# Rotary embedding by moving partitions instead of a second projection, in two attention layers of a four-layer network

## The edit

The second projections and their weights go away. In layer 3 one VectorE job now reads the projected keys from PSUM, multiplies them by cos into `mixed`, writes the products with sin 32 partitions further in four pieces into `turned`, and adds both into `kT`. In layer 2 ScalarE copies the projection with its bias out to SBUF (`plain`), and VectorE turns it with three multiplications (two of them moved by 64 partitions) and one addition in `pro_more`. Layer 2 has four projection jobs instead of six, at steps 0, 2, 4 and 8 instead of 0, 1, 3, 4, 6 and 9, and its split of q is at steps 6 to 9 instead of 7 to 10.

```diff
 # layer 3
-        plan = [("c", 0, 2), ("k", 0, 4), ("kr", 0, 5), ("k", 2, 6), ("kr", 2, 7), ("v", 0, 8), ("h", 0, 8.5),
+        plan = [("c", 0, 2), ("k", 0, 4), ("k", 2, 6), ("v", 0, 8), ("h", 0, 8.5),
                 ("v", 4, 9), ("q", 0, 10), ("kl", 0, 11), ("q", 2, 12), ("kl", 2, 13), ("vl", 0, 14), ("vl", 4, 15)]
         epi_slots = [3, 4.5]
...
-            to, table = (mixed, cos) if kind == "k" else (turned, sin)
-            ins = nc.vector.tensor_tensor(to[:, :, :], work[:, :].rearrange("p (a b) -> p a b", a=2),
-                                          table[:, :].unsqueeze(1).to_broadcast([P, 2, SEQ]), ALU.mult)
-            if kind == "k":
-                return ins
+            rows = work[:, :].rearrange("p (a b) -> p a b", a=2)
+            if m or not (isinstance(c, int) and c == 0):
+                eng.wait_ge(S["rope"], MT * c + m)
+            nc.vector.tensor_tensor(mixed[:, :, :], rows, cos[:, :].unsqueeze(1).to_broadcast([P, 2, SEQ]), ALU.mult)
+            for at in range(0, P, 32):
+                ins = nc.vector.tensor_tensor(turned[at ^ 32:(at ^ 32) + 32, :, :], rows[at:at + 32, :, :],
+                                              sin[at:at + 32, :].unsqueeze(1).to_broadcast([32, 2, SEQ]), ALU.mult)
             ins.then_inc(S["rope"], 1)
-            eng.wait_ge(S["rope"], (MT // 2) * c + m // 2 + 1)
-            return nc.vector.tensor_tensor(kT[par][:, m:m + 2, 0:SEQ], mixed[:, :, :], turned[:, :, :], ALU.add)
+            eng.wait_ge(S["rope"], MT * c + m + 1)
+            nc.vector.tensor_tensor(kT[par][:, m:m + 2, 0:SEQ], mixed[:, :, :], turned[:, :, :], ALU.add
+                                    ).then_inc(S["rope"], 1)
+            eng.wait_ge(S["rope"], MT * c + m + 2)
+            return nc.vector.memset(keep["scratch"][:, 1:2], 0.0)
 # layer 2
-            for k in range(KT):
-                ins = nc.vector.scalar_tensor_tensor(out=to[:, k, :], in0=pro[:, k * SEQ:(k + 1) * SEQ],
-                                                     scalar=biases[at][:, k:k + 1], in1=tables[at][:, :],
-                                                     op0=ALU.add, op1=ALU.mult)
...
+            for k in range(KT):
+                ins = nc.scalar.activation(plain[which][:, k, :], pro[:, k * SEQ:(k + 1) * SEQ], ACT.Identity,
+                                           bias=biases[which][:, k:k + 1])
+            return ins
+        def pro_more(dve, j, n):
...
+            dve.wait_ge(S["pro_copied"], 4 * n + j + 1)
...
+            nc.vector.tensor_tensor(mixed[:, :, :], plain[which][:, :, :], both(cos, slice(0, P)), ALU.mult)
+            nc.vector.tensor_tensor(turned[low, :, :], plain[which][high, :, :], both(sin, high), ALU.mult)
+            nc.vector.tensor_tensor(turned[high, :, :], plain[which][low, :, :], both(sin, low), ALU.mult
+                                    ).then_inc(S["rope"], 1)
+            dve.wait_ge(S["rope"], 2 * n + (1 if which == "k" else 2))
+            wait(dve, S[which + "_split"], n)
             nc.vector.tensor_tensor(bufs["whole"][which][:, :], flat(mixed[:, :, :]), flat(turned[:, :, :]),
                                     ALU.add).then_inc(S[which + "_ready"], 1)
...
-    stacked_attention(nc, keep, S, dram, dict(name=L, dim=HD, n_pro=6, n_epi=2, make=make,
-                                              turn_job=2,
-                                              split_slots=[7, 8, 9, 10], pro_at=spread([0, 1, 3, 4, 6, 9]),
+    stacked_attention(nc, keep, S, dram, dict(name=L, dim=HD, n_pro=4, n_epi=2, make=make,
+                                              turn_job=1,
+                                              split_slots=[6, 7, 8, 9], pro_at=spread([0, 2, 4, 8]),
```

More of the change, by code:

```diff
@@ L942, in make @@
         if latents:
-            wkr = sb("wkr", [P, KT, INNER])
             gammax, betax = sb("gammax", [P, KT]), sb("betax", [P, KT])
@@ L947, in make @@
             ch, cT = sb("ch", [P, QT, D]), sb("cT", [P, KT, SEQ])
-            weights += [(wkr[:, :, :], dram[L + "wkr"].rearrange("(k p) m -> p k m", p=P)),
-                        (gammax[:, :], dram[L + "gammax"]), (betax[:, :], dram[L + "betax"]),
+            weights += [(gammax[:, :], dram[L + "gammax"]), (betax[:, :], dram[L + "betax"]),
                         (cos[:, :], dram["cos64"]), (sin[:, :], dram["sin64"])]
@@ L985, in pro_fill @@
                 return project(nc, work, wkv, cT if latents else stream[par], (m, m + 1))
-            if kind == "kr":
-                return project(nc, work, wkr, cT, (m, m + 1))
             if kind == "kl":
@@ L1059, in pro_engine @@
         def pro_engine(j):
-            return "dve" if kinds[j][0] in ("h", "c", "kr") or (latents and kinds[j][0] == "k") else "act"
+            return "dve" if kinds[j][0] in ("h", "c") or (latents and kinds[j][0] == "k") else "act"
         def score_needs(u):
@@ L1066, in score_needs @@
             return kinds_at["q", u // 4 * 2] + 1 if u % 4 == 0 else None
-        frees = {"q": "scores", "k": "scores", "kr": "scores", "kl": "scores", "v": "pv", "vl": "pv"}
+        frees = {"q": "scores", "k": "scores", "kl": "scores", "v": "pv", "vl": "pv"}
         return dict(weights=weights, norm=norm, bias=bias, gate=2, empty=empty, fills=fills,
@@ L2455, in body @@
                                 pro_copy(j, batch(i, k + 2))
+                            for j in schedule_pro(h - 1) if fns.get("pro_more") else ():
+                                fns["pro_more"](dve, j, c + 2)
                             if h in split_slots:
@@ L2483, in _ @@
                         pro_copy(j, batch(0, n))
+                        if fns.get("pro_more"):
+                            fns["pro_more"](dve, j, n)
                     for r in range(len(split_slots)):
@@ L2716, in make @@
         sb, pro, epi = bufs["sb"], bufs["pro"], bufs["epi"]
-        wq, wqr, wk, wkr, wv, wo = w = [sb(n, [P, KT, D]) for n in ("wq", "wqr", "wk", "wkr", "wv", "wo")]
+        wq, wk, wv, wo = w = [sb(n, [P, KT, D]) for n in ("wq", "wk", "wv", "wo")]
         weights = [(w[i][:, :, :], dram[L + n].rearrange("(k p) m -> p k m", p=P))
-                   for i, n in enumerate(("wq", "wqr", "wk", "wkr", "wv", "wo"))]
-        biases = [sb(n, [P, 2]) for n in ("bq", "bqr", "bk", "bkr")]
-        weights += [(b[:, :], dram[L + n]) for b, n in zip(biases, ("bq", "bqr", "bk", "bkr"))]
+                   for i, n in enumerate(("wq", "wk", "wv", "wo"))]
+        biases = {n: sb("b" + n, [P, 2]) for n in "qk"}
+        weights += [(biases[n][:, :], dram[L + "b" + n]) for n in "qk"]
         bv, bo = sb("bv", [P, D]), sb("bo", [P, D])
@@ L2729, in make @@
         turned, mixed = sb("turned", [P, KT, SEQ]), sb("mixed", [P, KT, SEQ])
+        plain = {n: sb("plain" + n, [P, KT, SEQ]) for n in "qk"}
         def pro_fill(pe, j, n, rnd, buf):
@@ L2734, in pro_fill @@
                 pe.wait_ge(S["stream"][buf], 16 * (rnd + 1))
-            if j < 2:
-                return project(nc, pro, (wk, wkr)[j], cT[buf], range(KT))
+                return project(nc, pro, wk, cT[buf], range(KT))
+            if j == 1:
+                return turn(nc, keep, pro, h)
             if j == 2:
-                return turn(nc, keep, pro, h)
-            if j < 5:
-                return project(nc, pro, (wq, wqr)[j - 3], hT, range(KT))
+                return project(nc, pro, wq, hT, range(KT))
             return project_rows(nc, pro, cT[buf], wv, 0, D)
         def pro_copy(eng, j, n, buf):
-            if j == 2:
+            if j == 1:
                 return nc.scalar.copy(flat(hT[:, :, :]), pro[:, :])
-            if j == 5:
+            if j == 3:
                 return nc.vector.tensor_tensor(
@@ L2749, in pro_copy @@
                     bv[:, :].rearrange("p (h v) -> p h v", h=H).unsqueeze(1).to_broadcast([P, QT, H, HD]), ALU.add)
-            which, rotated = ("k", j == 1) if j < 2 else ("q", j == 4)
-            at = (2 if which == "k" else 0) + rotated
-            to = turned if rotated else mixed
+            which = "k" if j == 0 else "q"
+            wait(eng, S[which + "_ready"], n)
             for k in range(KT):
-                ins = nc.vector.scalar_tensor_tensor(out=to[:, k, :], in0=pro[:, k * SEQ:(k + 1) * SEQ],
-                                                     scalar=biases[at][:, k:k + 1], in1=tables[at][:, :],
-                                                     op0=ALU.add, op1=ALU.mult)
@@ L2757, in pro_copy, with both @@
[L2757 to L2762, removed]
+                ins = nc.scalar.activation(plain[which][:, k, :], pro[:, k * SEQ:(k + 1) * SEQ], ACT.Identity,
+                                           bias=biases[which][:, k:k + 1])
+            return ins
+        def pro_more(dve, j, n):
+            if j not in (0, 2):
+                return
+            which, cos, sin = ("k", tables[2], tables[3]) if j == 0 else ("q", tables[0], tables[1])
+            dve.wait_ge(S["pro_copied"], 4 * n + j + 1)
```

(29 more changed lines are left out.)

## The computation

```python
def rotate_half(x):
    x1, x2 = jnp.split(x, 2, axis=-1)
    return jnp.concatenate([-x2, x1], axis=-1)
# layer 2
q, k, v = proj(query, Wq, bq), proj(key, Wk, bk), proj(value, Wv, bv)
q = q * cos + rotate_half(q) * sin
k = k * cos + rotate_half(k) * sin
# layer 3
k_x = k_x * cos + neg_half(k_x) * sin        # the same turn, heads of 64
sim = einsum('bhid,bhjd->bhij', q * scale, concatenate([k_x, k_l]))
```

## Baseline

| what | before |
|---|---|
| median of 3 runs | 5709.54 us (5709.49 to 5710.92) |
| profiled execution, its own time | 5698.16 us |
| its span in the trace | 5696.4 us |
| PE / DVE / ACT / POOL busy, share of the span | 74% / 52% / 36% / 27% |
| granted TensorE clock, mean | 0.873 |

### One profiled run, no edit

One profiled execution on the slowest core, in us unless ns is written; L12 is line 12 of the kernel. 1 busy time (PEld: TensorE's weight loads), 2 busy tenths in 40 slices (PEclk: granted clock), 3 DMA queues, 4 the chain that ended last, 5 costly groups with the idle time before them and its releaser, 6 DMA issues. The chain is left out here.

```text
span 5696.4 us, 85095 instructions
## 1 busy us (share of the span) xinstructions
PE 4216.9 (74%) x24860; PEld 2912.5 (51%) x24861; DVE 2973.5 (52%) x8540; ACT 2062.2 (36%) x4644; POOL 1517.3 (27%) x1650
## 2 busy tenths in 40 slices
PE   4777388836946999997555827777979999995706
PEld 2554155514734777775435715554646666663305
DVE  4665367722443555555662246664216556555586
ACT  2667034311213555553111203333114444442371
POOL 5554423231031000001774533332100000000061
PEclk7999589868978999998777969998989999997958
DMA  4443322231125000000105943332000000001001
GB/s 108 88 84 66 94 52 49 47 114 64 64 75 185 5 6 6 4 4 23 55 5 150 250 116 76 76 75 53 0 26 5 6 4 6 6 0 46 0 0 59
DMA packets 216213, 306.33 MB, mean 54 GB/s; under 512 B 36983, under 2 KB 173007, under 8 KB 207794
## 3 DMA queue, kind: packets, MB, share of 16 engines
q1 hardware_dynamic: 177970, 258.19, 17.2%
q0 software_dynamic: 27648, 36.18, 2.6%
q10 hardware_dynamic: 10368, 9.44, 0.5%
HBM read 192.44 MB, written 140.12 MB: 58 GB/s over the span
## 5 line engine op out<-in xcount | busy, mean ns | idle before, releaser
L481 DVE TENSOR_REDUCE L1nmax<-L1score 128x2 f32<-128x512 f32 x256 | 174.7, 683 | 237.7 <-PE L1score L376 237.7
L1746 POOL DMA_INDIRECT x_slots<-L1fh,L1fslot_of x256 | 255.0, 996 | 79.4 <-issue 79.1
L1047 DVE TENSOR_REDUCE L3nmax<-L3score 128x1 f32<-128x512 f32 x256 | 173.9, 680 | 163.8 <-PE L3score L373 163.8
L314 ACT COPY L3pT<-L3ptp 128x512 f32<-128x512 f32 x256 | 150.1, 586 | 281.2 <-PE L3ptp L389 281.0
L1632 PE MATMUL L3fb<-L3fdownT,x 128*128 128x256 f32 x384 | 87.6, 389 | 215.6 <-DVE x L1600 215.2
L1055 ACT ACTIVATE L1prob<-L1score,L1nmax 128x256 f32<-128x256 f32 x512 | 239.3, 478 | 13.0 <-DVE L1nmax L481 8.4
L155 POOL TENSOR_TENSOR L3rstd<-L3mv,eps 128x2 f32<-128x2 f32 x48 | 9.4, 195 | 843.7 <-DVE L3mv L188 843.7
L2407 DVE CUSTOM_DVE_ANT_0 L0masked<-L0score,L0maskrows 128x256 f32<-128x256 f32 x512 | 192.4, 420 | 68.2 <-issue 65.5
L155 POOL TENSOR_TENSOR L1rstd<-L1mv,eps 128x2 f32<-128x2 f32 x32 | 6.2, 194 | 792.8 <-DVE L1mv L188 792.8
L2412 DVE TENSOR_REDUCE L0fnmax<-L0fscore 128x2 f32<-128x512 f32 x256 | 171.5, 684 | 87.8 <-PE L0fscore L2582 86.5
L2503 ACT ACTIVATE L0fprobT<-L0ftscore 128x512 f32<-128x512 f32 x256 | 147.4, 599 | 193.2 <-PE L0ftscore L2599 192.4
(11 more groups left out here) (516 smaller groups left out, 11635.7 us busy)
## 6 DMA issues: line engine op xcount, KB each, us to landing
L1fwgu<-in_L1fwgu SPq DMA_DIRECT2D x64, 384.0 KB, 3.6
L0ks<-k_parts SPq DMA_DIRECT2D x96, 128.0 KB
L1fwd<-in_L1fwd SPq DMA_DIRECT2D x64, 192.0 KB, 3.9
L2ks<-k_parts SPq DMA_DIRECT2D x96, 128.0 KB
x_slots<-L1empty SPq DMA_DIRECT2D x8, 1344.0 KB, 15.2
L1fxs<-x_slots SPq DMA_DIRECT2D x64, 168.0 KB, 4.3
m_slots<-L0fnothing SPq DMA_DIRECT2D x9, 1024.0 KB, 11.2
moe0rows<-m_slots SPq DMA_DIRECT2D x72, 128.0 KB, 2.0
```

Source lines behind the costliest of these rows:

```text
L314: nc.scalar.copy(pT[p][:, :, :].rearrange("p a b -> p (a b)"), ptp[:, :]).then_inc(S["pT_copied"], 1)
L481: return nc.vector.tensor_reduce(nmax[:, p, :], bank[:, :].rearrange("p (t k) -> p t k", t=QT), AX.X, ALU.max, negate=True)
L1047: return nc.vector.tensor_reduce(nmax[:, p, 0:1], bank[:, :], AX.X, ALU.max, negate=True)
L1746: nc.gpsimd.indirect_dma_start(dram["x_slots"], bass.IndirectOffsetOnAxis(slot_of[par][:, t, k:k + 1], 0), h[par][:, t, :], None, bounds_c ...
```

## On the chip

New time over old: 1.0142, so slower.

The changed kernel takes 5788.91 us (median of 4 runs, 5784.54 to 5793.52) against 5709.51 us before: a ratio of 1.0142, with a 95% interval of 1.0125 to 1.0159. It is 79 us slower.

The account below looks back on a forecast made before the run. TensorE was taken to pace layer 3, and the wait for the parts of q to make layer 2's batches late. The sum was 5709.5 + 48 (layer 3) - 25 (layer 2 and heads) = 5733, rounded to 5735 us; range 5690 to 5780.

Parts of the forecast that it names:

- the 48 us: Layer 3: 3.5 + 3.0 - 3.8 = 2.7 us a batch, about 3 with delays, so 16 x 3 = 48 us lost.
- The cost of a piece: Layer 3 key job: a 32-partition piece takes as long as the full 0.69 us, so six operations take 4.15 us.
- The waits of TensorE: Layer 3: the output projection's 0.78 us wait grows by about 3.5 us; step 8's transposes wait some 3 us more.
- The work taken off TensorE: Layer 3: each batch loses two projections by `wkr`, 1.89 us each, so 3.8 us of TensorE.
- Layer 2: Its batches gain 16 x 1.2 = 19 us through an earlier row maximum, plus some 6 us for heads: 25 us gained.
- shorter heads: Counted with layer 2's gain: some 6 us gained from shorter heads with fewer weights.
- The start-up of layer 3: Ahead of layer 3's first scores: no separate term; only some 6 us gained for shorter heads with fewer weights.
- The strongest way to a faster kernel: Layer 3 even, layer 2 gains 2.7 us a batch, 43 us, and the heads: about 5660 us; chance of faster 0.22.

## Afterwards

### Why the prediction was wrong

The forecast was slower, at 5735 us, in a range of 5690 to 5780; measured were 5789 us. The direction and the mechanism were right, one term was left out and a second was put in the wrong place.

The main cause, outright: in layer 3's attention the four moved pieces of the key rotation make each key job last 4.35 us on VectorE, where its copy out of PSUM was one operation of 0.69 us. All jobs share one bank, so TensorE waits behind it, 4.53 us ahead of the output projection and 3.08 us ahead of the transposes of step 8 in a batch, and its granted clock is 0.50, which is 1.2 GHz, in the work right behind these waits. With the pieces replaced by one operation that moves nothing (the turn is left out there), layer 3's scores take 846.2 us from the first to the last in place of 942.8 us (840.7 us before the change), and the whole kernel 5694 us. Of the 102 us lost there, 50 came back when TensorE was given useless products to compute in its waits, with VectorE's work unchanged. The 52 us that stayed are near the 48 us that the prediction had for this layer; the clock is what it lacked.

- **The cost of a piece** was taken to be that of the full operation, 0.69 us, as the row length is the same. It held: 0.686 us on 32 partitions, 0.689 on 64, 0.681 on 128. The Trainium skill, in "VectorE: DVE Perf Modes", section "First, the fixed hardware budget", counts ports and ALUs per lane, with one lane for each of 128 partitions; by that a piece of 32 leaves the other lanes without work, and the equal times agree with it.
- **The waits of TensorE** were right in place and size. The prediction had them from the single job bank: the output projection waits for the first key job, and the second one makes a division and the transposes behind it late. The output projection waits 4.53 us instead of 0.78, so 3.75 us more, where 3.5 were forecast; the transposes of step 8 wait 3.08 us, where some 3 were.
- **The work taken off TensorE**, 3.8 us a batch, was counted as gained. The step that failed is the sum behind it, 3.5 + 3.0 - 3.8 = 2.7 us a batch, "about 3" with delays, and 16 x 3 = 48 us. It took every TensorE duration from a trace in which the clock in layer 3 was 1.00 throughout. After the long waits TensorE was at 1.2 GHz for a while: the output projection (granted clock 0.50) took 3.78 us instead of 1.99, the products with v right behind it (0.74) 1.42 instead of 1.09, the transposes of step 8 (0.50) 1.11 instead of 0.66, and the v projection (0.60) 3.04 instead of 1.99. These sum to 3.6 us. With the measured waits, 3.75 + 3.08 - 3.8 + 3.6 = 6.6 us, near the measured 6.4 us a batch: 102 us where 48 were forecast. The Trainium skill describes this under "TensorE: Matmul & The Clock Gate", section "HAM oscillation — how this bites in real kernels": an array that waits long enough in every round of a loop starts each round at the low clock, and pays in every round. The trace agrees, with a granted clock of 0.50 while the output projection ran, though there the wait is for a transfer and here for VectorE. The hint was in the trace of before: in layer 2, behind a wait of 4.07 us, the key projection took 2.99 us at a granted clock of 0.63, where the others took about 1.9 to 2.0:

```profile
3702.20 2.99 PE L489 MATMUL L2pro<-L2cT,L2wk 128*128 128x256 f32 x8
```

- **Layer 2** was forecast to gain 25 us: 19 in its batches, because the row maximum whose transfer goes ahead of the parts of q would come 1.2 us earlier in each, and 6 in "shorter heads", the start-up of a layer ahead of its first scores. Neither size was worked out from a row. With layer 2's change alone the kernel gained 24 us, but the match is luck, as the gain is not in the batches. The stretch from the first to the last score went from 527.3 to 524.8 us in the changed kernel, and was 524.8 to 531.8 us in six traces with the same layer 2. The start-up, from the first projection to the first score, in which two batches are projected one after the other, fell from 57.8 to 44.1 us; where the rest of the 24 us lies isn't shown. In the batches compared the row maximum did come 1.4 us earlier. But the v projection moved from step 9 to step 8, and there it stands in TensorE's order ahead of the transposition of the row maxima, which began 0.3 us later than before. The parts of q were ready 3.2 us earlier after the start of a batch and left 0.5 us later. With v put back to step 9 in the kernel with layer 2's change alone, the stretch fell to 511.3 us, 16 us less than before the change. That the parts of q hang on the row maxima had been seen; that the new schedule delays these had not.
- **The start-up of layer 3** was counted, with "shorter heads", as a small gain if at all. The time from its first key projection to its first score rose from 38.8 to 46.7 us; the two longer key jobs stand there.

The strongest way to a faster kernel, that VectorE's lateness doesn't reach TensorE and layer 3 comes out even, did not happen. It is worth noting that even without any moved piece layer 3 is no faster than before (846.2 against 840.7 us), although TensorE has 3.8 us less to do in each batch: the key job still stands between TensorE and its next fill, with waits of 2.3 us at the output projection.

What stays open: with the key job cut in half the stretch was 924.9 us, hardly less than with whole jobs, while VectorE was busy 95% of the steps concerned. The halves also added 32 us to VectorE's work, so how much shorter pieces would bring at equal work wasn't separated. With whole jobs VectorE was busy 72% of these steps, so it is not shown either whether the amount of its work there costs, or that TensorE and VectorE wait for each other in turn over one bank; a second bank for the jobs was not tried. Nor was it tried to place the key jobs in steps 9 to 15, where VectorE waits for TensorE up to 2.4 us in a step.

### What to carry to other kernels

Work that is taken from the busiest engine and given to a less busy one is priced where it lands: VectorE was at 60% over the layer, and TensorE still waited for it in the steps that got the new work. An operation on 32 of 128 partitions cost as much here as the full one (0.69 us), so moving rows in four pieces is four operations. And where a change makes TensorE wait, the durations behind the wait may not be those of the trace before; a trace that has a similar wait elsewhere tells what they become. Lastly, a job that a shorter schedule moves ahead of a transfer's source, in the order of the same engine, delays the transfer: with the v projection put back one step the kernel took some 12 us less.

### What the runs showed of the hardware that was not expected

Useless work made the kernel faster: about 45 us more of TensorE busy time in layer 3 (849.87 against 805.16 us) took 50 us off its length, because the granted clock stayed at 1.00 instead of 0.92. Cutting a 512-wide operation of 0.69 us in two gives two of 0.43 us; an estimate from these two lengths is that about 0.17 us of each is independent of its length.
